# Graph attention scores: six matmuls a head with stacked high and low parts in place of nine

**Profile.** The page is one execution under the profiler, slowest core; times in us unless marked ns, Lnnn a source line. Parts: engine busy times, 40 slices in busy tenths (PEclk is TensorE's granted clock), DMA queues, the critical chain, the costliest instruction groups (busy, mean ns, idle before and its releaser), DMA issues.

```text
span 1040.6 us, 15023 instructions
## 1 busy us (share of the span) xinstructions
PE 996.6 (96%) x5191; PEld 848.5 (82%) x5227; DVE 775.1 (74%) x1078; ACT 635.5 (61%) x825; POOL 145.0 (14%) x185
## 2 busy tenths in 40 slices
PE   4999999999999999989999899999999999999898
PEld 4898999888889899978788778788787878788675
DVE  7446888867585869767753788888887878788487
ACT  4357777523322133879952667777777787778472
POOL 3003242410001002243320300000000000000013
PEclk9999999999999999989999899999999999999989
DMA  9562342456546763211105499999999999999886
GB/s 313 168 183 83 100 113 70 126 147 173 166 142 182 213 177 117 82 41 42 41 7 201 182 349 381 386 357 371 378 372 374 374 381 359 363 380 385 298 315 232
DMA packets 140508, 237.33 MB, mean 228 GB/s; under 512 B 6908, under 2 KB 48124, under 8 KB 137892
## 3 DMA queue, kind: packets, MB, share of 16 engines
q1 hardware_dynamic: 135780, 225.91, 63.5%
q0 software_dynamic: 1760, 6.37, 1.6%
q10 hardware_dynamic: 2912, 4.34, 1.1%
HBM read 206.56 MB, written 30.03 MB: 227 GB/s over the span
## 4 chain that ended last, share of the span: by engine, by line
PE 78%; DVE 9%; ACT 7%; DMA 3%; issue 2%; SPq 0%; POOL 0%; ACTq 0%; DVEq 0%; POOLq 0%
PE bank L1322 35%; PE bank L971 5%; PE bank L973 5%; PE bank L972 5%; PE bank L985 4%; PE bank L987 4%; PE bank L986 4%; PE bank L1204 2%; DVE wlo L1397 2%; DMA raw<-in_wffn 2%; PE bank L1121 2%; ACT dense L743 2%; PE bank L1048 2%; PE bank L1218 2%; PE bank L1309 1%
## 5 line engine op out<-in xcount | busy, mean ns | idle before, releaser
L1701 DVE TENSOR_TENSOR wlo<-raw,whi 128x2048 fp32r<-128x2048 f32 x72 | 164.6, 2289 | 28.3 <-ACT whi L869 27.9
L869 ACT ACTIVATE a_all<-raw 128x2048 fp32r<-128x2048 f32 x72 | 138.1, 1918 | 52.5 <-DMA raw<-in_wffn 29.0
L869 ACT ACTIVATE whi<-raw 128x2048 fp32r<-128x2048 f32 x72 | 137.9, 1916 | 42.4 <-DMA raw<-in_wffn 23.5
L1397 DVE TENSOR_TENSOR wlo<-raw,whi 128x1024 fp32r<-128x1024 f32 (+1 forms) x72 | 110.4, 1539 | 49.6 <-ACT whi L658 48.4
L658 ACT ACTIVATE whi<-raw 128x1024 fp32r<-128x1024 f32 (+1 forms) x72 | 89.0, 1242 | 90.8 <-PE bank L973 47.7
L1701 DVE TENSOR_TENSOR t_all<-raw,a_all 128x2048 fp32r<-128x2048 f32 x36 | 82.5, 2293 | 40.8 <-ACT a_all L869 40.6
L971 PE MATMUL bank<-a_all,whi 128*128 128x384 f32 x320 | 109.5, 342 | 0.2 <-DVE t_all L1473 0.2
L1322 PE MATMUL bank<-a_all,xg 128*128 128x512 f32 x360 | 106.7, 410 | 1.0 <-DVE t_all L1701 1.0
L973 PE MATMUL bank<-a_all,wlo 128*128 128x384 f32 x320 | 107.2, 335 | 0.0
L972 PE MATMUL bank<-a_all,whi 128*128 128x384 f32 x320 | 107.1, 335 | 0.0
L1322 PE MATMUL bank<-whi,t_all 128*128 128x512 f32 x288 | 100.4, 410 | 0.0
(11 more groups left out here) (276 smaller groups left out, 2041.5 us busy)
## 6 DMA issues: line engine op xcount, KB each, us to landing
raw<-in_wffn SPq DMA_DIRECT2D x144, 512.0 KB
raw<-in_wffn SPq DMA_DIRECT2D x72, 1024.0 KB
raw<-in_wall SPq DMA_DIRECT2D x28, 1024.0 KB
raw<-in_wall SPq DMA_DIRECT2D x32, 512.0 KB
yrows<-zero SPq DMA_DIRECT2D x24, 512.0 KB, 7.0
y_rows<-zero SPq DMA_DIRECT2D x8, 1024.0 KB, 8.7
dense<-yrows SPq DMA_DIRECT2D x8, 512.0 KB, 7.9
y_rows<-dense ACTq DMA_DIRECT2D x16, 256.0 KB, 5.6
```

Source lines behind the costliest of these rows:

```text
L869: act.activation(hi_ring[u % RAW], raw[:, u % RAW, :], ACT.Copy).then_inc(hi_done, 2)
L1397: dve.tensor_tensor(ring(wlo, k), part(k), ring(whi, k).bitcast(F32), ALU.subtract).then_inc(lo_done, width(k))
L1701: dve.tensor_tensor(lo_ring[u % RAW], raw[:, u % RAW, :], hi_ring[u % RAW].bitcast(F32), ALU.subtract)\
```

**Old kernel.**

| | us |
|---|---|
| median of 3 runs (1039.11 to 1041.12) | 1039.12 |
| span of the profiled execution | 1040.6 |
| TensorE busy in that span (5191 matmuls) | 996.6 |
| VectorE, ScalarE, GpSimd busy | 775.1, 635.5, 145.0 |
| score matmuls (144), first to last start | 410.1 to 522.2 |
| score matmuls of three heads in a row start, by the chain of waits | 464.90, 471.67, 478.64 |

**Reference program.**

```python
q2 = (q @ wiq.T + biq).reshape(N, H, D).transpose(1, 0, 2)
k2 = (k @ wik.T + bik).reshape(N, H, D).transpose(1, 0, 2)
v2 = (v @ wiv.T + biv).reshape(N, H, D).transpose(1, 0, 2)
scores = jnp.einsum('hnd,hmd->hnm', q2, k2) * scale + mask[None]
attn = jax.nn.softmax(scores, axis=-1)
out = jnp.einsum('hnm,hmd->hnd', attn, v2)
out = out.transpose(1, 0, 2).reshape(N, OUT_F)
return out @ wo.T + bo
```

**Modification.** The high part of q of a head and its low part are put in the two partition halves of one 128-row operand, the high part of k twice in those of another. One matmul over 128 rows then gives high x high and low x high; one more over 64 rows, high x low, completes a row tile: six matmuls a head. The operands are made per head, two heads ahead, on the 64 partitions of that head. GpSimd issues two DMAs a head that bring k's high part and q's low part to the other partition half. GpSimd also waits for its own last operation behind each low part. `pair_in`, `pair_hi` and `pair_lo` are semaphores.

```diff
@@ -167,7 +167,9 @@
         probT = a_all[:, 0:2 * NT * N].rearrange("p (a t n) -> p a t n", a=2, t=NT)
         mo_s = [(T_hi[:, KT // 2:, :], T_lo[:, KT // 2:, :])]
         mo_s += [tuple(a_all[:, (2 + i) * KT // 2 * N:(3 + i) * KT // 2 * N].rearrange("p (k n) -> p k n", k=KT // 2) for i in range(2))]
-        qk2 = xg_flat[:, 0:4 * N].rearrange("p (m a n) -> p m a n", m=2, a=2)
+        q_pair = xg_flat[:, 0:2 * N].rearrange("p (i n) -> p i n", i=2)
+        k_pair = a_all[:, 2 * NT * N:2 * NT * N + 2 * N].rearrange("p (i n) -> p i n", i=2)
+        k_low, q_low = (xg_flat[:, i * N:(i + 1) * N] for i in (2, 3))
         v_s = xg_flat[:, 4 * N:4 * N + 2 * NT * HD].rearrange("p (t a d) -> p t a d", a=2, t=NT)
         kv = [xg_flat[:, 2 * FD + i * 4 * P:2 * FD + (i + 1) * 4 * P].rearrange("p (a f d) -> p a f d", a=2, f=2) for i in range(2)]
 
@@ -217,6 +219,9 @@
         wf_split = sem("wf_split")
         qk_hi = sem("qk_hi")
         qk_lo = sem("qk_lo")
+        pair_hi = sem("pair_hi")
+        pair_lo = sem("pair_lo")
+        pair_in = [sem(f"pair_in{i}") for i in range(2)]
         mo_hi = sem("mo_hi")
         mo_lo = sem("mo_lo")
         ekey_ready = sem("ekey_ready")
@@ -335,6 +340,10 @@
         fill_start.update({MIX_AT + 3 * j: OUT + 2 * j for j in range(4)})
         fill_start[H + 1] = WO
 
+        def own_rows(h):
+
+            return slice(HD * (h % 2), HD * (h % 2) + HD)
+
         def width(k):
             return 2 if k in WIDE else 1
 
@@ -582,34 +591,44 @@
                         last = pool.tensor_copy(kb[:, i, :], ekey[:, 4 * j + i:4 * j + i + 1].to_broadcast([P, P]))
                     last.then_inc(kb_ready, 1)
 
-            def split2_lo(c):
-
-                for m in range(2):
-                    pool.wait_ge(qk_hi, 2 * KT + 2 * c + m + 1)
-                    pool.tensor_tensor(qk2[:, m, 1, :], dense[:, m * KT + c, :], qk2[:, m, 0, :].bitcast(F32), ALU.subtract)\
-                        .then_inc(qk_lo, 1)
+            def pair_low(h):
+
+                own, other = own_rows(h), own_rows(h + 1)
+                c = h // 2
+                pool.wait_ge(pair_hi, 2 * h + 1)
+                pool.tensor_tensor(q_low[own, :], dense[own, c, :], q_pair[own, h % 2, :].bitcast(F32), ALU.subtract).then_inc(pair_lo, 1)
+                pool.wait_ge(pair_hi, 2 * h + 2)
+                pool.dma_start(k_pair[other, h % 2, :], k_pair[own, h % 2, :]).then_inc(pair_in[h % 2], 16)
+                pool.wait_ge(pair_lo, 2 * h + 1)
+                pool.dma_start(q_pair[other, h % 2, :], q_low[own, :]).then_inc(pair_in[h % 2], 16)
+                pool.tensor_tensor(k_low[own, :], dense[own, KT + c, :], k_pair[own, h % 2, :].bitcast(F32), ALU.subtract).then_inc(pair_lo, 1)
+                pool.wait_ge(pair_lo, 2 * h + 2)
 
             def mo_low(kh, n):
 
                 pool.wait_ge(mo_hi, n)
                 hi_, lo_ = mo_s[kh]
                 pool.tensor_tensor(lo_, moT[:, 4 * kh:4 * kh + 4, :], hi_.bitcast(F32), ALU.subtract).then_inc(mo_lo, 1)
+                pool.wait_ge(mo_lo, n)
 
             mo_low(1, 1)
-            split2_lo(0)
+            pair_low(0)
+            pair_low(1)
             for h in range(H + 3):
-                if h % 2 == 1 and (h + 1) // 2 < KT:
-                    split2_lo((h + 1) // 2)
+                if h + 2 < H:
+                    pair_low(h + 2)
                 if h % 2 == 0 and h >= 4:
 
                     c = (h - 4) // 2
                     pool.wait_ge(av_hi, c + 1)
                     pool.tensor_tensor(T_lo[:, c, :], norm[:, 1, :], T_hi[:, c, :].bitcast(F32), ALU.subtract).then_inc(av_done, 1)
+                    pool.wait_ge(av_done, c + 1)
                 if 1 <= h <= H:
 
                     g = h - 1
                     pool.wait_ge(v_hi, g + 1)
                     pool.tensor_tensor(v_s[:, :, 1, :], v_tok[:, :, g, 0:HD], v_s[:, :, 0, :].bitcast(F32), ALU.subtract).then_inc(v_lo, 1)
+                    pool.wait_ge(v_lo, g + 1)
                 if h == FIRST2:
                     mo_low(0, 2)
 
@@ -769,13 +788,14 @@
 
                 act.activation(mo_s[kh][0], moT[:, 4 * kh:4 * kh + 4, :], ACT.Copy).then_inc(mo_hi, 1)
 
-            def split2_hi(c):
-
-                if c >= 1:
-                    act.wait_ge(sc_full, NT * 2 * c)
-                act.wait_ge(evicted, 4 * KT + c + 1)
-                for m in range(2):
-                    act.activation(qk2[:, m, 0, :], dense[:, m * KT + c, :], ACT.Copy).then_inc(qk_hi, 1)
+            def pair_high(h):
+
+                own = own_rows(h)
+                if h >= 2:
+                    act.wait_ge(sc_full, NT * (h - 1))
+                act.wait_ge(evicted, 4 * KT + h // 2 + 1)
+                act.activation(q_pair[own, h % 2, :], dense[own, h // 2, :], ACT.Copy).then_inc(pair_hi, 1)
+                act.activation(k_pair[own, h % 2, :], dense[own, KT + h // 2, :], ACT.Copy).then_inc(pair_hi, 1)
 
             for k in starts:
                 if k < PAIRS + 2 + H + 2 or k >= K2 + FIRST2:
@@ -788,7 +808,8 @@
                     mo_high(1)
                 if k == K2 + 2:
                     act.wait_ge(mix_full, H)
-                    split2_hi(0)
+                    pair_high(0)
+                    pair_high(1)
                 if k < V2:
                     if k == T_V + 4:
                         act.wait_ge(gp_full, gp["feat", 4 * H - 1] + 1)
@@ -816,8 +837,6 @@
                     g = h - 2
                     act.wait_ge(pt_full, NT * g + NT)
                     act.activation(probT[:, 0, NT - 1, :], pt_bank[NT - 1][:, 0:N], ACT.Copy).then_inc(pt_hi, 1)
-                if h % 2 == 1 and (h + 1) // 2 < KT:
-                    split2_hi((h + 1) // 2)
                 if h == FIRST2:
                     act.wait_ge(used, OUT + SPLIT)
                     mo_high(0)
@@ -841,6 +860,8 @@
                     for t in range(NT - 1):
                         act.wait_ge(pt_full, NT * g + t + 1)
                         act.activation(probT[:, 0, t, :], pt_bank[t][:, 0:N], ACT.Copy).then_inc(pt_hi, 1)
+                if h + 2 < H:
+                    pair_high(h + 2)
                 if 2 <= h < H + 2:
                     g = h - 2
                     act.wait_ge(av_full, g + 1)
@@ -1194,16 +1215,16 @@
             pe.wait_ge(v2_done, 2 * NT)
             for h in range(H + 2):
                 if h < H:
-                    lo = HD * (h % 2)
-                    q, kk = (qk2[lo:lo + HD, m] for m in range(2))
-                    pe.wait_ge(qk_lo, 2 * KT + 2 * (h // 2) + 2)
+                    own = own_rows(h)
+                    pe.wait_ge(pair_in[h % 2], 32 * (h // 2 + 1))
+                    pe.wait_ge(pair_lo, 2 * h + 2)
                     for t in range(NT):
                         if h >= 1:
                             pe.wait_ge(sc_done, NT * (h - 1) + t + 1)
-                        for n, (q_part, k_part) in enumerate(((0, 0), (0, 1), (1, 0))):
-                            last = pe.matmul(sc_bank[t][:, 0:N], q[:, q_part, t * P:(t + 1) * P], kk[:, k_part, :],
-                                             start=(n == 0), stop=(n == 2))
-                        last.then_inc(sc_full, 1)
+                        pe.matmul(sc_bank[t][:, 0:N], q_pair[:, h % 2, t * P:(t + 1) * P], k_pair[:, h % 2, :], start=True, stop=False)
+                    for t in range(NT):
+                        pe.matmul(sc_bank[t][:, 0:N], q_pair[own, h % 2, t * P:(t + 1) * P], k_low[own, :],
+                                  start=False, stop=True).then_inc(sc_full, 1)
                 fill(h, 0)
                 if h >= 2:
                     g = h - 2
```

**Outcome.** Run time went up by 1.9%.

The time rose from 1039.71 to 1059.78 us (medians of 4 runs each): ratio 1.0186, 95% interval 1.0170 to 1.0202, 20 us slower.

What follows compares the result with a forecast made beforehand. GpSimd's order was to bound the attention loop: 6.9 us a head, 7.4 with the output's low part, about 8.0 with handovers and waits, against 6.85; over some 13 turns 15 us, so 1054 us, range 1041 to 1069.

Steps and rivals of the forecast that it cites:

- a ring through v's low part: Attention loop: attention times v waits for v's low part, behind GpSimd's new work; about 8.0 us a head against 6.85.
- the sum: Attention loop, per head: copy, low parts, DMA issues, attention times v 6.9 us; with output's low part 7.4; handovers, waits: 8.0.
- some 13 turns: Attention loop: turns of one head each at about 8.0 us against 6.85, together 15 us, all on the path.
- the matmuls saved are mostly off the path: Attention loop: three fewer score matmuls a head save some 10 us if TensorE stayed the limit, which was not expected.
- the 0.6 that was taken: Attention loop, TensorE: three of nine score matmuls a head are worth about 0.6 us, nine taking 1.86.
- the next limit at 6.9 us a head: Attention loop, ScalarE: copies of q and k per head add about 0.47 us, giving 6.9, already as much as the period.

**Why the prediction came out as it did.**

The forecast was 1054 us, slower by 15, because GpSimd's longer list of work per head would hold up the attention loop; the time rose by 20 us to 1059.78. Direction, stage and engine were right. The path was not.

**The main cause of the loss is that the low part of the attention output comes late on GpSimd.** (The low part is the value minus its rounded high part.) It stands behind the new operands in GpSimd's order, about 3 us of work: two subtracts of 1.0 us and two DMA issues of 0.5 us. VectorE's next sum of the attention output overwrites the tile that this low part reads, waits for it, and with it wait the masking, the exponentials and attention times v. Four of nine steps of the loop are lengthened in this way, to between 9.3 and 11.2 us, against about 7 before. VectorE waited 14.7 us in five such places, and not at all before. With that one subtract put ahead of the operands the wait was gone, the loop ended 13.1 us earlier, of the 21.2 that it had lost, and the kernel took 1049.73 us; with v's low part put ahead instead the wait grew to 31.4 us and the kernel took 1072.32.

**The step that failed: a ring through v's low part.** The prediction had attention times v wait for v's low part, the last item of GpSimd's list, and took the output's low part for just 1.0 us more in that ring every second head. Making v's low part earlier cost 12.5 us, so it was not the main limit. It is the next one: once the output's low part was early, attention times v started 0.1 us behind the end of v's low part in each of nine steps, and TensorE lost 4.9 us there. The prediction missed that the output's low part has a consumer of its own, the reuse of its input tile by an engine that works in order.

**The size of the sum.** The ring was put at 8.0 us a step, over some 13 turns. The average was 8.54 over nine steps, in alternation and not evenly, so these lost 14.3 us; another 7.3 were lost in two places that the sum didn't have, told below. A DMA issue was taken at 0.75 us from another transfer and measured 0.54 and 0.52. The subtracts on 64 partitions take 1.0 us, as long as those on 128 before, as was assumed. That 15 us came near the 20 is luck: the sum was made of a path that did not set the pace.

**Not in the sum: 3.1 us at the operand of the mix branch.** The same order on GpSimd puts another old subtract, of 3.5 us, behind the new operands. TensorE's idle time ahead of the filler work that needs it grew from 2.54 to 6.82 us, and the step from head 5 to head 6 from 11.90 to 15.03.

**Not in the sum: 4.2 us at the loop's start.** VectorE builds the last part of the mask while GpSimd makes the first operands, and the same instructions become slower in sum. VectorE before, VectorE after, and GpSimd after (start, length):

```profile
407.16 0.23 DVE L1614 TENSOR_SCALAR dense<-dense 128x128 f32<-128x128 f32 x1
...
408.07 0.36 DVE L1617 TENSOR_SCALAR mask<-dense 128x384 f32<-128x384 f32 x1
```

```profile
406.47 1.47 DVE L1635 TENSOR_SCALAR dense<-dense 128x128 f32<-128x128 f32 x1
...
409.46 1.76 DVE L1638 TENSOR_SCALAR mask<-dense 128x384 f32<-128x384 f32 x1
```

```profile
409.96 1.04 POOL L604 TENSOR_TENSOR xg<-dense,a_all 64x384 fp32r<-64x384 f32 x1
```

A scaling of 0.36 us takes 1.76: it starts half a microsecond ahead of GpSimd's subtract, while GpSimd issues a DMA, and still ends 0.2 us behind the subtract. The six operations of this part took 3.06 us before (405.37 to 408.43) and 5.90 after (405.32 to 411.22), and the scores of head 1 start 2.8 us later; the step behind adds 1.4, whose cause was not isolated. No run kept GpSimd's first operands away from the mask, so this share is read from the rows and not shown by an experiment. The Trainium skill, SBUF — State Buffer, "Who interferes with whom", states that VectorE, in a two-port mode or with two inputs in SBUF, and a GpSimd operation that reads SBUF exclude each other for the whole instruction. The trace agrees: VectorE's scaling in the loop grew from 0.42 to 0.93 us on average, and one that started at 489.85 under a GpSimd subtract ending at 490.61 ended at 490.83. Which mode the scaling ran in, no row shows. That this was not the main cause in the loop is shown by the kernel with the output's low part put ahead of the operands: the scaling stayed at 0.93 us, and half of the loss was gone.

**Right: the matmuls saved are mostly off the path.** With all of GpSimd's older work put ahead of the operands, the kernel took 1045.42 us, and nine steps of the loop 64.59 us against 62.54 before the change. Three matmuls a head added to that kernel lengthened eight of these nine steps by 0.1 us each; the first took 1.0 us less, with a granted clock of 1.00 in its first 3.4 us against 0.64. Where TensorE does set the pace the saving is real: the steps from head 2 to head 4, which hold more filler work, took 8.17 us each before and 7.66 after, 0.5 us a head less, near the 0.6 that was taken. ScalarE, named as the next limit at 6.9 us a head, was busy for 58.53 of the 64.59; some of its time still goes in waits, so no single engine was shown to set that pace.

**Open.** With all of GpSimd's older work put ahead, the kernel is still 6 us slower than before, and its loop ends 7.6 us later. Of this the slow start makes 3.7 us, the step from head 5 to head 6 2.3 and the nine steps behind it 2.1; 0.4 are won back at its end. In the step from head 5 to head 6 the operand of the mix branch then came earlier (4.06 us of idle TensorE in place of 6.82), but the operands of head 6 came later, and TensorE stood idle for another 2.31 us until the DMA with q's low part had landed. An order that serves both, and one that lets VectorE's sum alternate between two tiles, which would take its wait away without any reordering, were not tried.

**What to carry to other kernels.**

An engine with much idle time can still become the limit when new work is put ahead of old work in its order: list what each of its results releases, tiles to be overwritten included, and put work that is needed two steps later behind work that is needed in the next one, unless, like the operands behind the 3.5 us subtract here, it then comes late itself. Before counting matmuls saved, check whether the stage would then be set by the engine that makes the operands. When a wait falls on an engine that works in order, all that stands behind it in its list is late as well, whether or not it needed the result.

**What was not expected of the hardware.**

A subtract on GpSimd takes 1.0 us on 64 partitions x 384 as on 128 x 384, so making operands per head doubles its work; ScalarE's copies behave alike, 0.52 us on 64 partitions and 0.52 on 128. TensorE's granted clock fell for a few microseconds behind the long waits. Busy time by stretch of the kernel after, around the wait that ended at 495.79 (stretch, length, busy and count of TensorE, its weight loads, VectorE, ScalarE and GpSimd, then the clock):

```profile
494.00:496.90 2.90, 1.11 (x6) 1.11 (x7) 2.81 (x9) 1.96 (x6) 0.34 (x1) 1.00 0.00 0
496.90:500.30 3.40, 3.40 (x13) 2.92 (x12) 1.85 (x4) 2.35 (x6) 0.68 (x1) 0.51 0.00 0
500.30:504.00 3.70, 3.70 (x19) 2.77 (x18) 3.09 (x10) 3.65 (x10) 2.96 (x5) 0.99 0.27 53
```

After 3.08 us of idle the clock stood near the lower of its two levels, 1.2 GHz, for 3.4 us, and was then back at 2.4. Over the nine slow steps it averaged 0.93, and 1.00 in the kernel with the output's low part put ahead, where the same 300 matmuls were busy for 59.06 us instead of 63.08: the stalled loop also slowed the matmuls between the stalls.
